# Moving fills to ScalarE, packing constants, computing norms in halves, and writing normalised values directly

## The diff under test

- Constants are packed on the host into three arrays, `first`, `second` and `third`, and loaded with one DMA each; `x` comes in three loads, the last issued by ScalarE's queue, as is `first`. VectorE and TensorE wait for `first` alone.
- GpSimd's fills of `kb`, `vE`, `vp`, `vd` and `h` go to ScalarE, one sixteenth of each buffer after the Gelus of each turn of the first expert block.
- Norms are computed in halves of 16 tiles; other work of VectorE (statistics, the first four groups) stands between the Newton steps.
- Normalised groups are written straight into `h`, and ScalarE's copy and VectorE's waits for it are gone; the rotary attention's norm keeps `xn`.
- The addition of `ctx @ Wf.T` to `h` moves from GpSimd (with a ScalarE copy out of PSUM) to VectorE, straight from PSUM. `x += beta` is cut into eight.
- Three loops of TensorE and some of VectorE are unrolled.

```diff
+PACKS = {"first": ("ident", "before", "head_of", "attr", "WrT"),
+         "second": ("WfT", "rwT", "gamma", "beta", "bo", "iota", "entry_p", "entry_t", "order"),
+         "third": ("WqT", "WqrT", "WkT", "WkrT", "WvT", "WoT", "causal_t", "cosq", "sinq", "cosk", "sink")}
...
+        X_CUTS = ((0, TILES // 4), (TILES // 4, TILES // 2), (TILES // 2, TILES))
...
         def _(sp):
-            for half in range(2):
-                s = slice(half * TILES // 2, (half + 1) * TILES // 2)
-                sp.dma_start(x[:, s, :], xt[:, s, :]).then_inc(x_in[half], 16)
-            for k in C:
-                sp.dma_start(C[k][:], a["c_" + k]).then_inc(const_in, 16)
...
+            for c, (t0, t1) in enumerate(X_CUTS[:2]):
+                sp.dma_start(x[:, t0:t1, :], xt[:, t0:t1, :]).then_inc(x_in[c], 16)
+            sp.wait_ge(x_in[2], 16)
+            for k in ("second", "third"):
+                sp.dma_start(packed[k][:], a["pack_" + k]).then_inc(late_in, 16)
+            sp.dma_start(causal[:], a["c_causal"]).then_inc(late_in, 16)
...
         def _(pool):
-            pool.memset(kb[:], 0.0).then_inc(fills, 1)
-            pool.memset(vE[:], 1.0).then_inc(fills, 1)
-            pool.memset(vp[:], 0.0).then_inc(fills, 1)
-            pool.memset(vd[:], 0.0).then_inc(fills, 1)
...
-            pool.tensor_tensor(x[:], x[:], beta[:].unsqueeze(1).broadcast_to([P, TILES, D]), ALU.add)\
-                .then_inc(beta_added, 1)
+            pool.wait_ge(late_in, LATE)
+            pool.wait_ge(sr_done, GROUPS + 2)
+            for g in range(GROUPS):
+                x_g = x[:, g * GT:(g + 1) * GT, :]
+                pool.tensor_tensor(x_g, x_g, beta[:].unsqueeze(1).broadcast_to([P, GT, D]), ALU.add).then_inc(beta_added, 1)
...
-            pool.wait_ge(a_act, 6)
-            with pool.Fori(0, GROUPS) as g:
-                hg = h[:, bass.ds(g * GT, GT), :]
-                pool.tensor_tensor(hg, hg, fh[:, tile(g), :].broadcast_to([P, GT, D]), ALU.add).then_inc(y_summed, 1)
...
-            pool.memset(qb, 1.0).then_inc(fills, 1)
...
         def _(act):
+            t0, t1 = X_CUTS[2]
+            act.dma_start(packed["first"][:], a["pack_first"]).then_inc(const_in, 16)
+            act.dma_start(x[:, t0:t1, :], a["x"].rearrange("(t p) d -> p t d", p=P)[:, t0:t1, :]).then_inc(x_in[2], 16)
...
-                if r != 2:
-                    hold(xn_ready[r], g + 1)
-                    act.activation(h[:, bass.ds(g * GT, GT), :].rearrange("p t d -> p (t d)"),
-                                   xn[:, u].rearrange("p t d -> p (t d)"), ACT.Copy).then_inc(h_kept[r], 1)
...
+            def fill(G):
+                for buf, value in ((kb, zeros), (vp, zeros), (vd, zeros), (vE, onesf), (h, onesf)):
+                    dims = " ".join("abcd"[:len(buf.shape) - 1])
+                    v = buf[:].rearrange(f"p {dims} -> p ({dims})")
+                    if buf is h:
+                        v = v.bitcast(BF16)
+                    n = v.shape[1] // SGROUPS
+                    ins = act.activation(v[:, bass.ds(G * n, n)], value[:, 0:1].broadcast_to([P, n]), ACT.Copy)
+                ins.then_inc(fills, 1)
...
+                if r == 1:
+                    act.wait_ge(xn_out[1], 16 * GROUPS)
                 with act.Fori(0, SGROUPS) as G:
                     for c in range(FC):
                         act.wait_ge(h_ready[r], G * FC + (c + 1))
                         act.activation(hid[:, c], bank[1 + c], ACT.Gelu).then_inc(gelu_done[r], 1)
+                    if r == 1:
+                        fill(G)
...
         def _(dve):
+            def make_rstd(ln, half, between=lambda k: None):
+                s = slice(half * TILES // 2, (half + 1) * TILES // 2) if half < 2 else slice(0, TILES)
+                even, odd = stat6[:, s, 0:3], stat6[:, s, 3:6]
...
+                dve.wait_ge(stat_done, ln * GROUPS + min(half + 1, 2) * HALF)
+                ch.did(dve.tensor_tensor(h0, even[:, :, 1], odd[:, :, 1], ALU.add))
...
+                between(0)
+                ch.settle()
...
-                            dve.wait_ge(xT_ready[r], g + 1)
-                            if r != 2:
-                                dve.wait_ge(h_kept[r], g - 1)
...
-                            ins = dve.tensor_scalar(xn[:, u, j, :], flat(x[:, tile(t), :]), mean[:, tile(t)],
+                            ins = dve.tensor_scalar(flat(h[:, tile(t), :]), flat(x[:, tile(t), :]), mean[:, tile(t)],
                                                     rstd[:, tile(t)], ALU.subtract, ALU.mult)
...
+                def first_groups(k):
+                    if k % 4 == 0:
+                        body(k // 4, k // 4 % 2)
+                make_rstd(ln, 1, first_groups)
...
+            make_rstd(LN_X, 0, second_half)
...
+            def y_sum(g):
+                h_g = h[:, bass.ds(g * GT, GT), :]
+                dve.wait_ge(a_pe, 5 + g // GT)
+                row = bank[g // GT][:, g % GT * D:(g % GT + 1) * D]
+                dve.tensor_tensor(h_g, h_g, row.unsqueeze(1).broadcast_to([P, GT, D]), ALU.add).then_inc(y_summed, 1)
...
+            make_rstd(LN_Y, 0, second_y)
+            make_negms(0)
+            y_sum(GROUPS - 1)
+            for t in range(TILES - GT, TILES):
+                y_stats(t)
+            make_rstd(LN_Y, 1)
+            make_negms(1)
+            dve.wait_ge(beta_added, GROUPS)
+            for g in range(GROUPS):
+                add_y(g)
+            make_rstd(LN_1, 0, last_stats)
...
                 if there and s0 == 0:
+                    if isinstance(g0, int) and g0 == GROUPS - 1:
+                        make_rstd(LN_3, 0)
                     add_out(g0)
```

More of the change, by code:

```diff
@@ L364, in by_group @@
                 body(g, g % 2)
-            with eng.Fori(first // 2, GROUPS // 2) as i:
-                for u in range(2):
-                    body(i * 2 + u, u)
+            if first < GROUPS:
+                with eng.Fori(first // 2, GROUPS // 2) as i:
+                    for u in range(2):
+                        body(i * 2 + u, u)
             for g in range(GROUPS, GROUPS + tail):
@@ L695, in _ @@
                            bank[5][:, 0:2 * P].rearrange("p (b c) -> p b c", c=VC)[:, :, 0:HA], ACT.Copy).then_inc(a_act, 1)
[L696 to L707, removed]
+            for half in range(2):
+                act.wait_ge(a_dve, 4 + half)
+                with act.Fori(half * GROUPS // 2, (half + 1) * GROUPS // 2) as g:
+                    for j in range(GT):
+                        t = g * GT + j
+                        ins = act.activation(flat(h[:, tile(t), :]), flat(h[:, tile(t), :]), ACT.Identity,
+                                             bias=negms[:, tile(t)], scale=rstd[:, tile(t)])
+                    ins.then_inc(y_normed, 1)
+            def fill(G):
[7 more added lines that the diff above has]
+                ins.then_inc(fills, 1)
             def ffn(r):
@@ L738, in _ @@
             ffn(1)
[L740 removed]
+            act.wait_ge(a_dve, 6)
             def normalise(g, u):
@@ L819, in hold, with tile_stats, group_stats @@
                 dve.sem_inc(spacer["dve"], 1)
[L821 to L827, removed]
+            newton = new_chain()
+            HALF = GROUPS // 2
+            LN_X, LN_Y, LN_1, LN_2, LN_3 = range(5)
+            def tile_stats(src, t):
+                ins = dve.bn_stats(flat(stat6[:, tile(t), :]), flat(src[:, tile(t), :]))
+                if t % GT == GT - 1:
+                    ins.then_inc(stat_done, 1)
+            def group_stats(g, ready, value):
                 hold(ready, value)
@@ L837, in make_mean @@
                 ch.settle()
[L838 to L841, removed]
+                ch.did(dve.tensor_scalar(m, h0, 0.5, None, ALU.mult))
+                ch.did(dve.scalar_tensor_tensor(q, h1, 0.25, h1, ALU.mult, ALU.mult))
@@ L842, in make_mean @@
+                ch.did(dve.tensor_scalar(v, h2, 1.0 / D, EPS, ALU.mult, ALU.add))
+                between(1)
                 ch.settle()
-                ch.did(dve.tensor_scalar(mean[:], halves[:, 0], 0.5, None, ALU.mult))
-                ch.did(dve.scalar_tensor_tensor(root[:], halves[:, 1], 0.25, halves[:, 1], ALU.mult, ALU.mult))
-                ch.did(dve.tensor_scalar(vareps[:], halves[:, 2], 1.0 / D, EPS, ALU.mult, ALU.add))
+                ch.did(dve.tensor_tensor(v, v, q, ALU.add))
@@ L854, in make_rstd @@
+                between(4)
                 ch.settle()
[L855 to L858, removed]
+                for i in range(3):
+                    ch.did(dve.tensor_tensor(q, r, r, ALU.mult))
+                    between(5 + 3 * i)
                     ch.settle()
-                    ch.did(dve.scalar_tensor_tensor(root[:], root[:], -0.5, vareps[:], ALU.mult, ALU.mult))
+                    ch.did(dve.scalar_tensor_tensor(q, q, -0.5, v, ALU.mult, ALU.mult))
+                    between(6 + 3 * i)
@@ L861, in make_rstd, with make_negms @@
                     ch.settle()
```

(115 more changed lines are left out.)

104 lines of the change are left out of this document (54 added, 50 removed).

## The program it belongs to

```python
x = x + attn_a(_layernorm(x))   # additive attention, 8 heads of 16
x = x + ffn(_layernorm(x))      # 8 experts, top 2
x = x + attn_b(_layernorm(x))   # rotary, 16 heads of 8, window 128
x = x + ffn(_layernorm(x))      # the same experts

def attn_a(h):
    fr = h @ Wr.T                              # b, n, heads, 16
    score = sl[:, :, :, None] + sr[:, :, None, :]   # sr: leaky(fr) . att_r
    ctx = softmax(score) @ fr                  # the same for every row n
    y = h + ctx @ Wf.T
    return _layernorm(y) * gamma + beta

def ffn(x):
    topv, topi = top_k(x @ router_w.T, 2)
    # sort the 8192 (token, expert) entries, cut them in 8 equal chunks
    h = gelu(einsum('ecd,edf->ecf', chunks, w1))
    y = einsum('ecf,efd->ecd', h, w2) * softmax_weight
    return zeros.at[rev].add(y)

def attn_b(x):
    q, k, v = rotary(x @ Wq.T), rotary(x @ Wk.T), x @ Wv.T
    return softmax(mask(q @ k.T * scale)) @ v @ Wo.T + bo
```

## Where the time went without the edit

| what | value |
|---|---|
| median of 3 | 906.44 us |
| the profiled execution, its span | 906.87 us, 905.0 us |
| busy PE, DVE, ACT, POOL | 633.9, 481.4, 447.7, 553.4 us |
| 23 to 50 us: first norm, projection, scores | PE busy 24.37 us, clock granted 1.00 |
| 66 to 104 us: second norm and sums | PE 0, DVE 27.96, ACT 13.03, POOL 22.03 us |
| 104 to 121 us: router of the first expert block | PE 14.39, DVE 10.05, ACT 9.29 us, clock 0.79 |
| 157 to 320 us: 16 turns of the first expert block | PE 129.71, ACT 57.47, POOL 117.52 us, clock 0.95 |
| 320 to 356 us: results combined, third norm | PE 0, DVE 22.82, POOL 18.60 us |
| 421 to 654 us: rotary attention | PE 228.31, DVE 214.92, ACT 206.47 us |
| `x += beta` on GpSimd | one instruction, 8.80 us from 46.91 |
| fill of `h` on GpSimd | 6.92 us from 343.81 |

### Profiler output for the unedited kernel

How to read it: one execution, slowest core, us unless ns; L and a number is a source line. 1 busy time by engine, 2 the same in 40 slices (tenths; PEclk the granted TensorE clock), 3 DMA queues, 4 the chain that set the end, 5 groups by cost and what they waited for, 6 DMA issues and landing times.

```text
span 905.0 us, 18856 instructions
## 1 busy us (share of the span) xinstructions
PE 633.9 (70%) x5346; PEld 449.9 (50%) x5346; DVE 481.4 (53%) x1355; ACT 447.7 (49%) x1067; POOL 553.4 (61%) x547
## 2 busy tenths in 40 slices
PE   0850346887876901975999999999766578887750
PEld 0330333565644700543777777777554356655540
DVE  5536874111111137897999999999667111111106
ACT  0513322433333233667999999989443143334314
POOL 7056202677777644687877887778400577777744
PEclk9975575999999955996999999999885699999985
DMA  6000120122232250254333232221020122222216
GB/s 188 0 1 0 42 97 15 44 76 73 76 97 77 67 221 1 71 177 138 100 96 87 84 85 80 84 81 39 1 93 0 36 71 75 75 72 75 76 54 256
DMA packets 51969, 69.67 MB, mean 77 GB/s; under 512 B 8929, under 2 KB 38625, under 8 KB 51169
## 3 DMA queue, kind: packets, MB, share of 16 engines
q1 hardware_dynamic: 43744, 52.50, 18.3%
q0 software_dynamic: 8192, 16.79, 6.1%
HBM read 48.28 MB, written 20.97 MB: 77 GB/s over the span
## 4 chain that ended last, share of the span: by engine, by line
POOL 31%; PE 23%; issue 20%; DVE 9%; DMA 8%; SPq 3%; ACT 2%; POOLq 1%; DVEq 1%; ACTq 0%
POOL sb_results L649 14%; PE bank L1308 8%; POOL sb_results L570 7%; POOL y_dram L576 6%; DMA sb_results<-xn_dram,sb_tcol 5%; PE bank L1278 3%; PE ps_s L1300 2%; PE ps_s L1191 2%; PE ps_s L1287 1%; DMA qk_dram<-sb_results 1%; DMA sb_results<-y_dram 1%; DVE sb_results L1053 1%; PE ps_s L1255 1%; POOL sb_vp L637 1%; DVE sb_x L1079 1%
## 5 line engine op out<-in xcount | busy, mean ns | idle before, releaser
L570 POOL DMA_INDIRECT sb_results<-xn_dram,sb_tcol x128 | 122.7, 958 | 149.6 <-DVE sb_ecol L1032 111.8
L649 POOL TENSOR_TENSOR sb_results<-sb_results,sb_c_causal_t 128x512 f32<-128x512 f32 x128 | 163.6, 1279 | 40.9 <-ACT sb_results L795 39.2
L576 POOL DMA_INDIRECT y_dram<-sb_results,sb_ecol x128 | 125.2, 978 | 58.9 <-issue 37.1
L726 ACT ACTIVATE sb_results<-ps_s 128x512 f32<-128x512 f32 x96 | 57.3, 597 | 208.0 <-PE ps_s L1300 208.0
L801 ACT ACTIVATE sb_results<-ps_s,sb_nm 128x128 f32<-128x128 f32 x512 | 147.6, 386 | 13.2 <-DVE sb_nm L1128 10.8
L1308 PE MATMUL bank<-sb_w2b,sb_results 128*128 128x128 f32 x1024 | 131.3, 291 | 0.0
L1308 PEld LDWEIGHTS bank<-sb_w2b,sb_results 128*128 128x128 f32 x1024 | 129.0, 208 | 1.4 <-issue 1.0
L1048 DVE COPY sb_xs<-ps_s 128x512 f32<-128x512 f32 x32 | 22.1, 692 | 168.5 <-PE ps_s L1287 168.5
L1124 DVE COPY_PREDICATED ps_s<-sb_causal,ps_s 128x256 f32<-128x256 int32 x256 | 97.0, 424 | 11.3 <-PE ps_s L1350 10.3
L1128 DVE TENSOR_REDUCE sb_nm<-ps_s 128x2 f32<-128x256 f32 x256 | 96.0, 417 | 0.0
L1300 PE MATMUL ps_s<-sb_xs,sb_w1b 128*128 128x512 f32 x192 | 92.2, 618 | 1.6 <-DVE sb_xs L1048 1.6
(11 more groups left out here) (164 smaller groups left out, 1066.4 us busy)
## 6 DMA issues: line engine op xcount, KB each, us to landing
sb_h<-qk_dram SPq DMA_DIRECT2D x32, 288.0 KB
sb_kb<-qk_dram SPq DMA_DIRECT2D x288, 32.0 KB
sb_results<-y_dram SPq DMA_DIRECT2D x6, 1024.0 KB, 9.5
qk_dram<-sb_results SPq DMA_DIRECT2D x8, 768.0 KB, 5.4
xn_dram<-sb_h SPq DMA_DIRECT2D x16, 256.0 KB, 2.0
sb_w1b<-in_w SPq DMA_DIRECT2D x16, 256.0 KB, 2.8
sb_w2b<-in_w SPq DMA_DIRECT2D x16, 256.0 KB, 3.3
sb_results<-xn_dram,sb_tcol POOLq DMA_INDIRECT x128, 2.5
```

Source lines behind the costliest of these rows:

```text
L570: pool.indirect_dma_start(xg[:, k, j, :], None, xn_dram[n], bass.IndirectOffsetOnAxis(ap=tcol[:, k, j:j + 1], axis=0))\
L576: pool.indirect_dma_start(y_dram[n], bass.IndirectOffsetOnAxis(ap=ecol[:, k, j:j + 1], axis=0), ys[:, k, j, :], None).then_inc(y_out[r][k] ...
L649: pool.tensor_tensor(pTc[:, s % LANES].rearrange("p (k q) -> p k q", q=P), pT[:, s % LANES].rearrange("p (k q) -> p k q", q=P), C["causal_ ...
```

## Timing with the edit

The kernel now needs 1.3% less time.

| what | before | after |
|---|---|---|
| median | 906.62 us of 4 (903.45 to 907.54) | 894.4 us of 4 (892.51 to 895.38) |
| ratio, 95% interval | | 0.9869 (0.9839 to 0.9898) |
| the profiled execution, its span | 906.87 us, 905.0 us | 895.38 us, 893.5 us |

The account below looks back on a forecast made before the run. Bounds: TensorE waiting for VectorE's norms at stage boundaries; GpSimd's indirect DMAs and gathered tokens in the first expert loop. Terms 5.5 + 1.5 + 3 + 7 + 6 + 3.4 = 26.4 us gave 880 us, range 868 to 893.

Parts of the forecast that it names:

- Start: First normalised group at the kernel's start: three loads of x, early pack and interleaved statistics bring it about 5.5 us sooner.
- Normalised values written directly: First pipeline and both routers: no waiting for copies into the 32-tile buffer saves 1.5 us, then about 3 us each.
- The 3 us a router: Both router norms: losing ScalarE's copy and its wait saves about 3 us each of 17 us, 6 us in all.
- 3.4 us after attention: Between attention's last addition and the second router's first group: the Newton chain shrinks by 3.4 us.
- Second norm: Before the first router: sums on VectorE and halves start ScalarE near 77 instead of 82.28; 7 us in all.
- the lesser contention behind it: Second norm, behind ScalarE's earlier start: less contention brings the gain up to the first normalised group to 7 us.
- Softmax scaling: Scaling of 4.31 us beside GpSimd's beta addition: eight pieces and an earlier start save about 3 us.
- Fills in ScalarE's idle time: First expert loop: fills cost ScalarE about 2.2 us a turn but fit in its 5.69 us of idling.
- The rival, that the fills hold back the Gelus: First expert loop: fills delay all 16 turns by 2.2 us, adding 35 us, 915 us; chance of slower 0.04.
- dropping the fill behind the loop: After the first expert loop: removing GpSimd's 6.92 us fill gives nothing, as VectorE's norm ran on beside it.

## Looking back

### Why the prediction was right in direction and half of the gain was missing

The main cause of the gain is the start. VectorE's first normalised group begins at 14.56 us instead of 23.29, and two parts of the change are both needed for it: VectorE waits for the first constants alone, and GpSimd no longer fills buffers beside it. With the constants loaded separately again and all of them waited for, that group began at 22.07 and the kernel took 899.6 us (894.4 with the change). With the fills back on GpSimd alone it began at 20.77 and the kernel also took 899.6 us: one small operation of VectorE stood 6.34 us until four fills in a row had ended. The two losses of 5.2 us are largely the same lead and can't be added.

Half of the forecast gain was missing because a copy was priced that cost nothing, and because two costs were left out: a table load that this copy had hidden, and Newton steps that were moved into the routers.

- **Start, forecast 5.5 us, measured 8.7.** The forecast named the packed constants, three loads of `x` and statistics between the Newton steps. It left out the fills: it looked for their price only on ScalarE and after the first expert loop, not beside VectorE at the start. With the fills on GpSimd the parts that it named were worth 2.5 us there, so that meeting 5.5 was luck. Packing as such is not shown to matter: with 24 separate loads the five constants that the first norm needs had landed by 10.05 us, and the group waited for the last load, at 21.41.
- **Normalised values written directly, forecast 1.5 us in the first pipeline and 3 in each router; measured -2.4, -1.4 and -2.1.** This is the step that failed. The three stages hold 13.4 of the missing 14.9 us (26.4 forecast, 11.5 between the ends of the two spans): 7.5 us that were promised and did not come, 2.4 us lost in the first pipeline, and 3.5 us lost in the routers. The 3 us a router were the time in which TensorE was not busy there (14.4 us busy of some 17), put down to ScalarE's copy and its wait. But the copy ran beside TensorE and VectorE: before the change it ended only 0.5 us of VectorE's waits in the first router and 1.0 us in the second. With the copies put back into the changed kernel the routers took 18.24 and 18.69 us (18.64 and 18.61 without them) and the kernel 890.5 us, 3.9 less than the change (the 95% intervals of the two just touch). With neither the copies nor the interleaved Newton steps the routers took 16.09 and 16.07 us, against 17.22 and 16.50 before, so that 1.1 and 0.4 us are the most that the copies and the unrolled loops together can have cost.
- **Why the first pipeline lost time.** The first copy had also brought ScalarE's table load forward. Without it the load of 1.28 us stands behind the first transposes, from 17.70 to 18.98. In the profiled execution of the change TensorE was then busy 0.06 us between 22 and 24 us, and its granted clock averaged 0.63 of the full 2.4 GHz from 24 to 28, part of it at the lower level of 1.2 GHz. One activation of 128x1 ahead of ScalarE's first wait moved the load to 2.37 us; TensorE then was busy 0.77 us between 22 and 24, the clock stayed at 1.00 up to 28, the pipeline took 26.4 instead of 29.1 us, and the kernel 892.1 us (its interval overlaps that of the change). Of the 2.7 us between these two traces some 1.2 are the later transposes of the fourth group (9.53 instead of 8.35 us after the first normalised group) and some 1.5 the slower matmuls (two pairs of 1.64 and 2.08 us instead of 1.07 and 1.13). In four other traces with the late load the stage took 28.5 us. In one of them, that of the run with GpSimd let go early, the clock did not fall from 24 to 28 us, but the first pair of matmuls behind the load took 2.08 us: the late load costs 2.1 to 2.7 us in the stage either way. Before the change, too, the first such pair took 2.07 us (at 27.38), so that the clock of 1.00 given for 23 to 50 us there does not hold for its first few us. "ScalarE: Activation LUTs" in the Trainium skill, section "Step-by-step: what each stage is for", says that the compiler puts such a load right before the activation that needs it. The trace agrees on the place; the load itself took 1.28 us and the activation followed at 18.99, against about 2.7 us for a load with its drain on that page.
- **Why the routers lost time.** The second half's Newton steps were moved between the first groups. The forecast booked what that saves ahead of the group (3.4 us after attention, measured 3.3) and not what it costs behind. In VectorE's timeline the steps stand between the groups and behind logits that wait for TensorE, and the fifth group, which needs them, comes late: 9.14 us after the first group. With all Newton steps ahead of the first group it came after 6.58 us, and the routers took 16.1 us instead of 18.6, but the norms ahead grew by 3.0 us, so that interleaving gains less than 0.5 us a router. It still gains 1.9 us in the first norm. The kernel without it took 900.9 us, 6.5 more than the change; the stages account for 2.8 of that, and the rest is not located. A low clock was the rival cause. Matmuls on zeros raised it only from 0.75 to 0.81 in the first router, and the stage went from 18.64 to 18.42 us, so that this run alone does not settle it. But VectorE waited for TensorE about as long with the interleaving (1.81 us up to the fifth group) as without it (1.73), so the clock is not what makes the difference between the two.
- **Second norm, forecast 7 us, measured 4.3.** The first part came as forecast: ScalarE's norm started at 66.84 instead of 82.28, of which 6.6 us were won in this stage (5.3 forecast). The part that failed is the lesser contention behind it: from ScalarE's start to the router's first group 24.10 us went by, 2.3 more than before (21.81). ScalarE's 12.42 us, GpSimd's 12.53 us of products and VectorE's additions follow as a chain, and GpSimd starts only at 71.97 because it waits for the second half. Letting it go did not help: with GpSimd let go after the first half its products began 1.93 us behind ScalarE's start instead of 5.13, four Newton steps of VectorE then stood 1.1 to 1.3 us each behind products, the way to the router stayed at 24.06 us, and the kernel took 893.7 us. "SBUF — State Buffer" in the Trainium skill, section "Who interferes with whom", says that a VectorE operation with two inputs in SBUF contends with a GpSimd operation that reads SBUF, and that in the modes with two ports the one that issued first blocks the other for its whole instruction. The trace agrees for the products (1.22 us beside 1.26); with the fills back the wait spanned four instructions. The sums on VectorE were not undone by themselves.
- **Softmax scaling, 3 us, measured 3.2.** The number was right, 1.16 us instead of 4.31. The traces fit the reason given: before, the scaling ended at 56.00, right behind the long beta addition (55.71); after, it runs beside pieces of 1.28 us. No run undid it by itself.
- **Fills in ScalarE's idle time, forecast free, and no cost shows.** They took 1.9 us a turn (2.2 had been reckoned; 1577 columns at 0.60 us for 512 make 1.85), and ScalarE still idled 3.88 us. With no fills the loop took 182.3 us, with them 181.8 to 184.0 in seven traces. The rival, that the fills hold back the Gelus for 35 us (915 us in all), fell here. That dropping the fill behind the loop gives nothing was right too: with it back, the way from the first combination to the third norm took 24.8 us in both.
- **What stays open.** 4.2 us of the lead went between the first router and the end of attention, where nothing had been forecast, and 2.7 came back in the second expert block. Of the 4.2, 2.5 lie ahead of the third norm, a stretch of 237.1 us in the change (234.5 before) that took 234.5 to 238.0 in the seven traces with the same code there, so that it may be scatter. The other 1.6 lie in attention: 297.3 us before, 298.2 to 299.5 in all eight traces of changed kernels, with the fills on either engine. No run tells its cause.

### What to carry to other kernels

A copy that ends almost no wait is not worth its busy time, and taking it away can move something that hung on it: look at what each engine's first instruction brought with it, and give a table load an instruction of its own ahead of the first wait. Steps that are interleaved into a pipeline are delayed by its waits and delay what needs them: book the saving ahead and the price behind together. Early GpSimd work that looks idle can hold VectorE, so look at the length of VectorE's small operations beside it. And let the first operation wait only for the constants that it needs: see when they land, and when the last of all lands.

### What the runs showed of the hardware

- A VectorE `tensor_scalar` of 128x16, some 0.2 us by itself, took 6.34 us while GpSimd ran fills: it began at 10.08 and ended at 16.42, right behind the fourth fill (16.39), not with the one that was running (which ended at 10.60).
- In the run with GpSimd let go early, four Newton steps of 0.17 us became 1.1 to 1.3 us, one for each of GpSimd's first four products of some 1.3 us, so that the sooner start gave nothing.
- TensorE's granted clock fell back at the end of an idle 3.66 us although matmuls had just raised it (0.98 over the wait, 0.50 over the 1.6 us behind it): the four transposes behind the wait took 1.12 us, and 0.60 us at 20.60 in the changed kernel.
